# Score products over 32 rows instead of 16, and idle products ahead of the first values and in the logits

### What is the reference?

```python
q = (hidden_states @ Wq.T).reshape(b, l, NUM_HEADS, FEATURE_DIM).transpose(0, 2, 1, 3)
k = (hidden_states @ Wk.T).reshape(b, l, NUM_KV_HEADS, FEATURE_DIM).transpose(0, 2, 1, 3)
v = (hidden_states @ Wv.T).reshape(b, l, NUM_KV_HEADS, HEAD_DIM).transpose(0, 2, 1, 3)
q = taylor_exp(q)          # [1, x / 2, x (x) x / (4 sqrt 2)], so that q.k = 1 + s/4 + s*s/32
k = taylor_exp(k)
kv = jnp.cumsum(k[..., None, :] * v[..., :, None], axis=2)
num = jnp.einsum('bhlD,bhldD->bhld', q, kv)
den = jnp.einsum('bhlD,bhlD->bhl', q, jnp.cumsum(k, axis=2)) + EPS
y = (num / den[..., None])
...
probs = jax.nn.softmax(x @ Wg + bg, axis=-1)      # router logits, 8 experts
scores = jax.nn.sigmoid(x @ Wm + bm)              # a ninth column
```

### What was edited?

Score products take all 32 partitions of a head, zeros included, as rows of the contraction. Each attention issues ten idle products ahead of its first values, behind the scores of the units 2 and 3 (for later sequences behind a wait that stood there before). In the logits of the first three sequences two idle products stand ahead of each of the four token tiles. `WARM_EXPERTS` was not used.

```diff
-        WARM_PROJECT, WARM_EXPERTS, WARM_FEATURES, WARM_ROWS = 56, 32, 14, 10
+        WARM_PROJECT, WARM_FEATURES, WARM_ROWS = 56, 14, 10
+        WARM_ATTEND, WARM_LOGITS = 10, 2
...
                         for i, head in enumerate(unit_heads(n)):
-                            rows = slice(QUAD * (head % 4), QUAD * (head % 4) + HD)
+                            rows = slice(QUAD * (head % 4), QUAD * (head % 4) + QUAD)
                             last = nc.tensor.matmul(bank[:, i, at:at + N - P * j],
                                                     qk[rows, HG + g, P * j:P * j + P], qk[rows, g, P * j:N],
                                                     start=True, stop=True)
...
                 def values(n):
                     g, blocks, _ = UNITS[n]
-                    if n == 0 and b > 0:
-                        pe.wait_ge(attn_added, b)
+                    if n == 0:
+                        if b > 0:
+                            pe.wait_ge(attn_added, b)
+                        keep_clock(WARM_ATTEND, att[1])
...
                 for i in range(NT):
                     at = 16 * (NT * b + i)
+                    if b < B - 1:
+                        keep_clock(WARM_LOGITS)
                     for c in range(2):
```

### What did one profiled run look like?

How to read it: one execution, slowest core, us unless ns; L and a number is a source line. 1 busy time by engine, 2 the same in 40 slices (tenths; PEclk the granted TensorE clock), 3 DMA queues, 4 the chain that set the end, 5 groups by cost and what they waited for, 6 DMA issues and landing times.

```text
span 485.3 us, 8346 instructions
## 1 busy us (share of the span) xinstructions
PE 432.4 (89%) x2944; PEld 296.2 (61%) x2945; DVE 253.1 (52%) x851; ACT 155.7 (32%) x306; POOL 84.7 (17%) x121
## 2 busy tenths in 40 slices
PE   7998999989999989988998999777799999999274
PEld 4566754338472358553677333656798999998262
DVE  6689136971189921686014250323544555655884
ACT  1011304552226532159322445002523434434000
POOL 1000001430004510024000223710141212212100
PEclk9999997559995569999997555766989999999755
DMA  8776200011000000063000000223052122121514
GB/s 283 279 262 230 86 1 1 1 60 28 1 0 1 1 1 2 0 244 147 2 0 1 1 1 0 83 75 85 18 155 60 48 48 58 38 63 42 129 41 130
DMA packets 26405, 32.85 MB, mean 68 GB/s; under 512 B 13972, under 2 KB 23252, under 8 KB 25796
## 3 DMA queue, kind: packets, MB, share of 16 engines
q1 hardware_dynamic: 22980, 27.68, 17.8%
q0 software_dynamic: 1872, 3.88, 2.4%
q10 hardware_dynamic: 1520, 0.86, 0.6%
HBM read 26.94 MB, written 7.78 MB: 72 GB/s over the span
## 4 chain that ended last, share of the span: by engine, by line
PE 73%; DVE 11%; ACT 4%; another core or an unknown queue 3%; issue 3%; POOL 2%; DMA 2%; DVEq 0%; ACTq 0%; POOLq 0%
PE upper L1379 9%; PE upper L1506 8%; PE ring L1363 8%; PE ring L1492 7%; PE ring L1277 5%; PE ring L1496 4%; ACT probs L615 3%; PE ring L1283 3%; POOL probs L558 2%; PE upper L1205 2%; PE ring L1251 2%; PE ring L1217 2%; PE upper L1331 2%; PE upper L1312 2%
## 5 line engine op out<-in xcount | busy, mean ns | idle before, releaser
L558 POOL TENSOR_SCALAR_AFFINE_SELECT probs<-probs 128x256 f32<-128x256 f32 (+1 forms) x72 | 43.5, 605 | 255.3 <-ACT probs L615 254.9
L615 ACT ACTIVATE probs<-ring,ones 128x768 f32<-128x768 f32 (+1 forms) x54 | 51.9, 993 | 39.6 <-PE ring L1363 28.6
L1363 PE MATMUL ring<-qk 16*128 16x512 f32 (+3 forms) x276 | 59.8, 722 | 2.5 <-ACT probs L615 2.5
L1379 PE MATMUL upper<-probs,va 128*32 128x512 f32 (+3 forms) x384 | 52.2, 658 | 9.2 <-POOL probs L558 9.1
L700 ACT ACTIVATE probs<-ring,qk 128x128 f32<-128x128 f32 x138 | 38.0, 375 | 61.0 <-PE ring L1496 36.8
L1506 PE MATMUL upper<-w,probs 128*128 x276 | 50.6, 335 | 3.2 <-DVE probs L1014 3.2
L1363 PEld LDWEIGHTS ring<-qk 16*128 16x128 f32 x276 | 26.4, 274 | 36.3 <-ACT probs L615 31.8
L1506 PEld LDWEIGHTS upper<-w,probs 128*128 128x128 f32 x276 | 45.6, 194 | 4.0 <-issue 3.7
L745 DVE SCALAR_TENSOR_TENSOR wide<-w,wdw,wide 128x512 f32<-128x512 f32 (+1 forms) x42 | 42.7, 1056 | 0.6
L1492 PE MATMUL ring<-xsT,qk 128*128 128x128 f32 x276 | 37.9, 289 | 0.6 <-ACT xsT L692 0.6
L857 DVE RECIPROCAL rden<-upper 128x24 f32<-128x24 f32 x8 | 2.5, 308 | 67.9 <-PE upper L1312 43.9
(11 more groups left out here) (301 smaller groups left out, 684.4 us busy)
## 6 DMA issues: line engine op xcount, KB each, us to landing
w<-in_w SPq DMA_DIRECT2D x1, 4608.0 KB, 13.3
w1a<-in_w1a SPq DMA_DIRECT2D x1, 3072.0 KB, 10.5
tokens_by_expert<-in_empty_rows SPq DMA_DIRECT2D x1, 2254.0 KB, 11.5
probs<-tokens_by_expert SPq DMA_DIRECT2D x23, 96.0 KB
w<-in_x SPq DMA_DIRECT2D x4, 512.0 KB, 3.7
w<-in_x SPq DMA_DIRECT2D x8, 256.0 KB, 4.8
w1b<-in_w1b SPq DMA_DIRECT2D x1, 1536.0 KB, 14.6
x_all<-ffn_by_token SPq DMA_DIRECT2D x4, 384.0 KB, 4.6
```

Source lines behind the costliest of these rows:

```text
L558: nc.gpsimd.affine_select(diag, diag, heads + [[1, P]], ALU.is_ge, minus_one, base=0, channel_multiplier=-1).then_inc(p_ready, 1)
L615: nc.scalar.activation(squares(n), score_bank(b, n)[:, :, 0:unit_width(n)], ACT.Square, bias=ones[:, 0:1], scale=0.25).then_inc(sq_done, 1)
L1363: last = nc.tensor.matmul(bank[:, i, at:at + N - P * j], qk[rows, HG + g, P * j:P * j + P], qk[rows, g, P * j:N], start=True, stop=True)
L1379: last = nc.tensor.matmul(att[g % 2][QUAD * q:QUAD * q + QUAD, P * j:N], va[:, j, h, :], squares(u)[:, i, at:at + N - P * j], start=(j == ...
```

### How long did it take before?

| what | value |
|---|---|
| median of 3 runs | 489.43 us (488.39, 489.43, 496.58) |
| profiled execution | 487.07 us, span 485.3 us |
| mean granted TensorE clock | 0.831 |
| TensorE busy | 432.4 us (89%) |
| VectorE, ScalarE, GpSimd busy | 253.1, 155.7, 84.7 us |
| chain that ended last | TensorE 73%, VectorE 11%, ScalarE 4% |

### Did it help?

The kernel now needs 5.5% less time.

The changed kernel took 462.69 us (461.08, 462.69, 462.74) against 489.43 us; the ratio is 0.9454, with a 95% interval of 0.9419 to 0.9489. The profiled execution has a span of 460.9 us and a mean granted TensorE clock of 0.922, against 485.3 us and 0.831.

A forecast was written before the change was run, and what follows sets the result against it. In the attentions TensorE's clock was taken to decide which engine bounds the product stream feeding ScalarE and GpSimd. 489.4 - 27.6 (attentions) - 3 (transposes, projections) + 4.2 (idple products) = 463.0 us, 8 in 10 between 456 and 485.

The forecast's parts named there:

- the first wait: In each attention, the wait for the first masked scores; ten idple products were to fill its 0.66 us ahead of first values.
- 4.2 us paid: Price of 24 idple products in the logits and 40 ahead of values: 6.7 us, about 2.5 of it in waits.
- half of 0.21 us each: Price of one added idple product at the high clock, in the logits and ahead of values.
- 9.2 us each: Gain per attention kept at the higher clock, 31.4 against 22.3 us; claimed for three, 27.6 us.
- 3 us less the price of 24 products: Outside the attentions: about 3 us won on transposes and projections that started at the low clock; 24 idple products in the logits.
- The other side: Every attention falls, the third too, and 64 idple products are paid: 500 us; slower by over 2% had 0.05.

### Why was the prediction right?

Forecast were 463 us (456 to 485) from 489.4; measured were 462.7.

**What the gain is.** It was forecast to be TensorE's clock in the attentions, and it is. In the trace before, the clock is granted at 0.50 (1.2 GHz) in the first, second and fourth attention, and these take 31.6, 31.4 and 36.0 us; the third, at 1.00 (2.4 GHz), takes 22.3. After the change they take 23.8, 23.5, 23.2 and 28.9 us: 22.0 of the 24.4 us between the two spans.

**The main cause: the rows of the score products.** With 32 rows and none of the new idle products the kernel took 465.5 us beside a kernel before of 491.8 us, and the four attentions took 96.1 us in place of 121.3. With 32 rows in the fourth attention alone, one execution showed three attentions of 30.9 to 31.7 us that stayed at 0.50 though TensorE was busy for 6.00 of 6.00 us, and a fourth that began as low and returned to 1.00 about 12 us in. The fourth attention began low, or fell early, in all five traces in which it has 32 rows, and the clock came back in each 7 to 12 us behind its start; in the two traces in which it has 16 rows the clock was low at its end, in one of them after it had been back for 7 us behind ten idle products. With 24 rows all three times (460.1 to 476.3 us) lay below those of the kernel before (487.3 to 496.2), and in the one trace taken the clock fell in each of the first three attentions and came back, and in the fourth it came back only 22 us in; the four took 110.5 us.

The added rows multiply zeros, so they count without any data in them. The edit widens both the weight load and the product itself, and which of the two matters no run separates. The Trainium skill, in "TensorE: Matmul & The Clock Gate", section "What's actually happening", says that the ratio follows how busy TensorE has lately been; the busy share alone does not sort the attentions here, as 6.00 busy us in 6.00 went with a clock that stayed at 0.50 with 16 rows, and 5.13 in 6.00 with one that stayed at 1.00 with 32. The Trainium skill, in "TensorE: Matmul & The Clock Gate", section "Architectural detail: the array is 16× 32×32, not 1× 128×128", describes the array as blocks of 32 by 32; the 24 rows, which need as many such blocks as 16, took 460.1 to 476.3 us against 487.3 and more, so here the rows did not count by whole blocks.

**The rows cost nothing.** It was assumed that 32 rows take as long as 16. The third attention at the high clock took 22.25 us with 16 rows and 22.26 with 32, and in it the median score product took 533 ns and the median weight load of one 184 ns in both. The Trainium skill, in "TensorE: Matmul & The Clock Gate", section "Step-by-step: what each phase is for", says of the weight load that its time goes by the columns and that the count of rows doesn't matter; the 184 ns with 16 and with 32 rows agree.

**The idle products, where a step missed.** They were forecast to hold the clock over the first wait and through the logits, for 4.2 us paid. With 32 rows and without the ten per attention the clock held over the first wait of the first three attentions all the same, so they were not needed there. They were booked at half of 0.21 us each, less the wait that they fill, or some 0.4 us per attention; ten took 1.27 us, and they cost 0.9 us in the third attention (22.3 us without, 23.2 with them), 0.4 to 0.7 in the first and nothing that shows in the second. With 16 rows they did carry the first three attentions past the first wait, and the kernel with idle products alone took 470.5 us, its four attentions 107.8 us, over half of the way from 121.3 to 96.1; but the clock fell again behind them in the second and the fourth, the latter at about 270 us after 3.91 busy us of 4. So rows and idle products are substitutes for the first wait, and in these traces only the rows held what comes after. The products in the logits were forecast to guard the clock into the fourth attention, and did not: it fell between 249 and 250 us, just as that attention began, and was low for 10 us. What they did was to delay the fall: in the five traces without them it came 6 to 9 us ahead of that attention, in the three with them between 1 us ahead of its start and 4 us behind it. The stretch ahead of the fourth attention took 33.2 us in the changed kernel and 34.8 us in the same kernel without them.

**The sum.** Three attentions were booked at 9.2 us each, 27.6, less the 40 products. Measured were 7.8, 8.0 and 7.1, and -0.9 for the third. In the fourth the clock was low for its first 10 us, and its ten idle products ran there at the low clock, 2.3 us; without them, and with the clock low for only part of 257 to 261 us, the fourth took 25.6 us in the trace of the kernel that leaves out the products in the attentions. Outside the attentions 3 us less the price of 24 products, 2.5 us, were booked, and 2.9 came out, of which 1.6 us lie behind the second attention, whose transposes and first projections now run at the high clock, and 1.6 in the stretch with the logits, against 0.3 lost behind the first. So the attentions gave 22.0 us where 27.6 less 1.7 for the products had been booked, the rest gave about 2.5 where 0.5 had been, and the two spans differ by 24.4 us where the sum has 26.4. That the medians, 26.7 us apart, came within 0.3 us of the forecast is luck: two of its terms erred in opposite directions, and the kernel before alone varies by more than that between executions (487.1 to 496.6 us).

**The other side.** The case in which zero rows and ten products hold nothing, and all is slower at 500 us, did not come: zero rows hold the clock by themselves. Its 500 us were also too low for what it describes, as the third attention was to fall too and its 9.2 us were left out of that sum; with them it comes to 509 us.

Open is which of the three parts is best left out: without the products in the attentions the kernel took 461.4 us (453.8 to 463.6) in a later comparison, which overlaps 461.1 to 462.7, and without those in the logits 464.3 us (463.6 to 467.7).

### What carries over to other kernels?

When TensorE shows busy without a gap and the granted clock stays at 0.50, look at the shape of the products: padding a contraction of 16 rows with zeros to 32 cost no time and brought 25 us of 121 back here. Judge a clock remedy by the stretches of the trace and by more than one execution, since a stretch that was spared once (22.3 us) took 30.9 us in another with the same code. Idle products help over a wait, but they can cost time in a stretch that would have kept the clock without them (up to 0.9 us for ten).

### What was unexpected?

- With 16 rows a fall needs no wait: at about 270 us in the kernel with idle products alone, the clock fell after 4 us in which TensorE was busy for 3.91.
- With 24 rows, in the one execution traced, the clock neither held nor stayed low: in the first attention it was at 0.50 from about 81 to 92 us and then at 1.00.
